# Conv operands in PSUM, stages split, new orders, and 18 gated products on GpSimd in a two-layer conv and expert kernel

## What was changed

- **18 products to GpSimd.** Of the 80 gated products of layer 0 (one per up-step), the 18 in `BY_POOL` are made by GpSimd: ScalarE copies the second bank into the new SBUF tile `second_h` (`hc`, two buffers), and GpSimd multiplies silu and copy (`hp`). Six of the 18 have 256 columns (steps 4, 9, 14, 20, 25, 30), twelve have 512.
- **Conv operands in PSUM.** `value_i`, `tanh_o`, `add_w`, `add_h` are gone: silu of the input and the row inputs are written back into bank I, their turned copy into bank F, tanh of the output gate into bank O. The two scans along rows read bank I, those along columns bank F, `og` reads bank O. A scan still reads its factors from SBUF. F and I are freed by the scans along columns (`sc`), O by `og`.
- **Scans of 512 columns.** The zero columns between lines are gone; instead there are factors for each direction (`lam_fw`, `lam_rw`, `lam_fh`, `lam_rh`) with a zero at each line's first or last place. ScalarE makes them in two operations where it had one.
- **Normalising.** `NORM_BY_SCALAR` keeps units 2, 3, 4 only; VectorE normalises units 5 to 8, for norm a and norm e.
- **Stages split.** The steps of the statistics, of the choice of experts, of the doubled silu and of the exit are words of their own in `DVE_ORDER` with semaphores of their own, so that other work stands between them in place of `link`. It has 330 words for 264.
- **Buffers.** `HIDDENS` is 24 halves for 16. All five orders are new. In `SP_ORDER` the load of layer 1's conv weights comes first, and one store stands ahead of the gates of unit 7.

Counted in the new `PE_ORDER`, the banks of F, I and O of units 2 to 5 are taken again 9, 9, 6 / 8, 13, 6 / 11, 12, 4 / 11, 11, 7 up-steps after the product. `GT` of unit 8 stands behind the 106th of 112 up-steps; before it stood behind the 104th.

```diff
-NORM_BY_SCALAR = {"a": (2, 3, 4, 5, 6, 7, 8), "e": (2, 3, 4, 5, 6, 7, 8)}
-SILUS, HIDDENS, WEIGHTED = 3, 16, 2
+NORM_BY_SCALAR = {"a": (2, 3, 4), "e": (2, 3, 4)}
+SILUS, HIDDENS, WEIGHTED, COPIES = 3, 24, 2, 2
+BY_POOL = (4, 9, 14, 20, 25, 30, 35, 39, 43, 47, 51, 55, 59, 63, 67, 71, 75, 79)
...
-        FREED = {"za": s_z["a"], "ze": s_z["e"], "tf": s_tanh_f, "vi": s_value, "to": s_tanh_o, "y": s_conv,
+        FREED = {"za": s_z["a"], "ze": s_z["e"], "sc": s_scan_h, "og": s_gated, "y": s_conv,
...
+            def hidden_product(k):
+                n = sorted(BY_POOL)[k]
+                m = STEPS_OF[0][n]
+                c = columns_of(STEP[m][0])
+                pool.wait_ge(s_silu, n + 1)
+                pool.wait_ge(s_second, k + 1)
+                wait_down(pool, m)
+                nc.gpsimd.tensor_tensor(hidden_of(m), silu_h[:, n % SILUS, 0:c], second_h[:, k % COPIES, 0:c],
+                                        ALU.mult).then_inc(s_hid0_pool, 1)
...
+            def copy_second(k):
...
+                act.wait_ge(s_upb, m + 1)
+                if k >= COPIES:
+                    act.wait_ge(s_hid0_pool, k - COPIES + 1)
+                nc.scalar.activation(second_h[:, k % COPIES, 0:c], bank("U", m, 1)[:, 0:c], ACT.Copy).then_inc(s_second, 1)
...
-                nc.scalar.activation(by_image(body(lam_w, u), u), square(tanh_f, u), ACT.Copy, bias=0.5,
-                                     scale=0.5).then_inc(s_lam_w, 1)
+                lambdas(lam_fw, u, slice(1, SEQ), square(tanh_f, u))
+                lambdas(lam_rw, u, slice(0, SEQ - 1), square(tanh_f, u)).then_inc(s_lam_w, 1)
...
-                nc.scalar.activation(turned(body(add_h, u), u), by_image(body(add_w, u), u),
-                                     ACT.Copy).then_inc(s_add_h, 1)
+                nc.scalar.activation(turned(bank("F", u), u), square(bank("I", u), u), ACT.Copy).then_inc(s_add_h, 1)
...
-                nc.vector.scalar_tensor_tensor(by_image(body(add_w, u), u), square(tanh_f, u), 1.0, square(value_i, u),
-                                               ALU.subtract, ALU.mult).then_inc(s_add_w, 1)
+                nc.vector.scalar_tensor_tensor(t, tanh_f[:, 0:c], 1.0, t, ALU.subtract, ALU.mult).then_inc(s_add_w, 1)
...
-                    nc.vector.tensor_tensor_scan(fwd[:, 0:end], lam[:, 0:end], add[:, 0:end], 0.0, ALU.mult, ALU.add)
+                    nc.vector.tensor_tensor_scan(fwd[:, 0:c], lam_f[:, 0:c], add[:, 0:c], 0.0, ALU.mult, ALU.add)
...
-                nc.vector.scalar_tensor_tensor(gated[:, 0:c], tanh_o[:, 0:c], 1.0, gated[:, 0:c],
+                nc.vector.scalar_tensor_tensor(gated[:, 0:c], bank("O", u)[:, 0:c], 1.0, gated[:, 0:c],
```

More of the change, by code:

```diff
@@ L41 @@
[L41 to L50, removed]
@@ L112 @@
 PAIR = [(u, q) for u in range(len(UNITS)) for q in range(EXPERTS[layer(u)] // 2)]
-STEPS_0 = sum(1 for u, _ in STEP if layer(u) == 0)
+STEPS_OF = [[n for n, (u, _) in enumerate(STEP) if layer(u) == l] for l in range(LAYERS)]
 def pairs_before(u):
@@ L150, in residents, with by_pool_before @@
     first, end = images(u)
-    return [v for v in range(SECOND) if images(v)[0] < end and images(v)[1] > first]
+    return [v for v in range(len(UNITS)) if layer(v) == 0 and images(v)[0] < end and images(v)[1] > first]
+def by_pool_before(n):
+    return sum(m < n for m in BY_POOL)
 def chunk(pair):
@@ L507, in store_rows @@
             def store_rows(v):
-                u = SECOND + v
+                u = [u for u in range(count) if layer(u)][v]
                 first, end = images(u)
@@ L514, in _ @@
             played(SP_ORDER, {"in1": second_in, "up1": second_up, "gates": broadcast_gates, "store": store_rows})
-            sp.wait_ge(s_out, 16 * (count - SECOND))
+            sp.wait_ge(s_out, 16 * sum(layer(u) for u in range(count)))
         @block.gpsimd
@@ L548, in pads @@
             def pads(_):
-                for t in (lam_w, lam_h, add_w, add_h):
-                    last = nc.gpsimd.memset(t[:, 0:SCAN:PAD], 0.0)
+                for t in (lam_fw, lam_fh):
+                    nc.gpsimd.memset(t[:, 0:TOK:SEQ], 0.0)
+                for t in (lam_rw, lam_rh):
+                    last = nc.gpsimd.memset(t[:, SEQ - 1:TOK:SEQ], 0.0)
                 last.then_inc(s_pads, 1)
@@ L587, in sum_rows @@
                     pool.wait_ge(s_heads, u)
-                nc.gpsimd.tensor_tensor(square(gated, u), by_image(body(fwd_w, u), u), by_image(body(rev_w, u), u),
-                                        ALU.add).then_inc(s_sum_w, 1)
+                c = columns_of(u)
+                nc.gpsimd.tensor_tensor(gated[:, 0:c], fwd_w[:, 0:c], rev_w[:, 0:c], ALU.add).then_inc(s_sum_w, 1)
             def sum_columns(n):
@@ new lines, in aggregate, with make, spreads @@
+            def aggregate(n):
+                def make(u):
+                    dve.wait_ge(s_stats[n], u + 1)
+                    for k in range(tiles_of(u)):
+                        last = nc.vector.bn_aggr(moments[n][:, k, :], stats[n][:, k, :])
+                    last.then_inc(s_moments[n], 1)
+                return make
+            def spreads(n, eps):
+                def make(u):
+                    t = tiles_of(u)
+                    dve.wait_ge(s_moments[n], u + 1)
+                    if u:
+                        dve.wait_ge(s_rstd[n], u)
+                    nc.vector.tensor_scalar(spread[n][:, 0:t], moments[n][:, 0:t, 1], eps, None,
+                                            ALU.add).then_inc(s_spread[n], 1)
+                return make
@@ L948, in sum_columns @@
                 dve.wait_ge(s_scan_h, u + 1)
[L949 removed]
+                c = columns_of(u)
+                link(nc.vector.tensor_tensor(fwd_h[:, 0:c], fwd_h[:, 0:c], rev_h[:, 0:c], ALU.add))
                 dve.wait_ge(s_sum_w, u + 1)
[L951 removed]
+                nc.vector.tensor_tensor(square(gated, u), square(gated, u), turned(fwd_h, u),
                                         ALU.add).then_inc(s_sum_h, 1)
```

320 lines of the change are left out of this document (175 added, 145 removed).

## The program it belongs to

```
z    = layernorm(x)                       # over the 64 channels
i, o, f = split(z @ in_w + in_b)          # 3 x 64
lam  = sigmoid(f);  v = (1 - lam) * silu(i)      # widened to 32 x 2 x 2 = 128 channels
s    = scan_h(v) + flip(scan_h(flip v)) + scan_w(v) + flip(scan_w(flip v))
       # h_t = lam_t * h_(t-1) + v_t, along H and along W, both directions
out  = layernorm(sum_d(s * sigmoid(o))) @ out_w + out_b;   x = x + out
t    = layernorm(x);  gates = top-2 of softmax(t @ gate_w + gate_b)
x    = x + sum_e gates_e * expert_e(t)
```

## Where the time went without the edit

| | |
|---|---|
| median of 3 runs | 261.69 us (261.26 to 262.43) |
| the profiled execution | 262.96 us |
| its span (first to last instruction) | 261.1 us |
| mean granted TensorE clock | 0.961 |

### One profiled run, no edit

How to read it: one execution, slowest core, us unless ns; L and a number is a source line. 1 busy time by engine, 2 the same in 40 slices (tenths; PEclk the granted TensorE clock), 3 DMA queues, 4 the chain that set the end, 5 groups by cost and what they waited for, 6 DMA issues and landing times.

```text
span 261.1 us, 3879 instructions
## 1 busy us (share of the span) xinstructions
PE 217.1 (83%) x1013; PEld 134.5 (52%) x1013; DVE 219.8 (84%) x591; ACT 166.8 (64%) x392; POOL 162.6 (62%) x182
## 2 busy tenths in 40 slices
PE   0843887698999797999799888779698998989992
PEld 0633854477676545665355446246445636465441
DVE  3988899999999899999999999999986979517033
ACT  3572887279447375546486547789679986684570
POOL 3565589658558642776738989657657787704232
PEclk9999999599799997799999999999799999999999
DMA  3790015855205900049100950000520070052621
GB/s 113 156 227 12 1 33 134 171 87 127 38 1 115 203 13 0 0 105 204 21 0 7 216 107 1 1 0 0 124 43 0 4 161 3 1 120 47 144 57 40
DMA packets 20210, 18.52 MB, mean 71 GB/s; under 512 B 5703, under 2 KB 15069, under 8 KB 20189
## 3 DMA queue, kind: packets, MB, share of 16 engines
q1 hardware_dynamic: 20168, 18.28, 33.9%
q10 hardware_dynamic: 20, 0.00, 0.0%
HBM read 17.56 MB, written 0.72 MB: 70 GB/s over the span
## 4 chain that ended last, share of the span: by engine, by line
PE 36%; DVE 31%; issue 14%; POOL 10%; ACT 7%; DMA 1%; POOLq 1%; DVEq 0%; ACTq 0%
PE bank L1059 12%; PE bank L1060 10%; PE bank L1166 8%; POOL total L619 5%; DVE hidden L1005 5%; PE bank L1063 4%; DVE weighted L1024 3%; DVE rev_h L942 2%; ACT hidden L782 2%; ACT norm_e L661 2%; DVE rows L967 1%; DVE rev_w L942 1%; DVE shift_a L893 1%; DVE fwd_h L941 1%; DVE best_at L990 1%
## 5 line engine op out<-in xcount | busy, mean ns | idle before, releaser
L1059 PE MATMUL bank<-tok_z,up_hi 128*128 128x512 f32 (+1 forms) x224 | 91.3, 414 | 6.6 <-DVE rows L967 1.4
L1060 PE MATMUL bank<-tok_z,up_lo 128*128 128x512 f32 (+1 forms) x224 | 84.4, 381 | 0.0
L619 POOL TENSOR_TENSOR total<-total,weighted 128x512 f32<-128x512 f32 (+1 forms) x47 | 58.5, 1245 | 22.0 <-DVE weighted L1027 12.3
L1166 PE MATMUL bank<-hidden,down 128*64 128x512 f32 (+1 forms) x288 | 64.2, 571 | 3.1 <-DVE hidden L1005 2.0
L1059 PEld LDWEIGHTS bank<-tok_z,up_hi 128*128 128x128 f32 x224 | 45.7, 204 | 31.1 <-issue 12.7
L773 ACT ACTIVATE silu_h<-bank 128x512 f32<-128x512 f32 (+1 forms) x80 | 40.2, 513 | 25.4 <-PE bank L1060 19.2
L1060 PEld LDWEIGHTS bank<-tok_z,up_lo 128*128 128x128 f32 x224 | 46.0, 205 | 5.4
L782 ACT ACTIVATE hidden<-bank,expert_bias 128x512 f32<-128x512 f32 x64 | 40.5, 689 | 8.6 <-PE bank L1060 8.4
L1005 DVE TENSOR_TENSOR hidden<-silu_h,bank 128x512 f32<-128x512 f32 (+1 forms) x80 | 42.8, 567 | 0.5 <-PE bank L1060 0.5
L1166 PEld LDWEIGHTS bank<-hidden,down 128*64 128x64 f32 x288 | 18.3, 141 | 36.1 <-issue 22.1
L1024 DVE TENSOR_TENSOR weighted<-bank,gates_b 128x512 f32<-128x512 f32 (+1 forms) x35 | 19.6, 574 | 0.4 <-POOL total L619 0.4
(11 more groups left out here) (126 smaller groups left out, 392.6 us busy)
## 6 DMA issues: line engine op xcount, KB each, us to landing
gates_b<-gates_dram SPq DMA_DIRECT2D x12, 512.0 KB, 6.3
gates_b<-gates_dram SPq DMA_DIRECT2D x6, 1024.0 KB, 9.8
up_raw<-in_L_ffn_w_dram SPq DMA_DIRECT2D x8, 192.0 KB, 4.5
up_raw<-in_L_ffn_W_dram SPq DMA_DIRECT2D x2, 512.0 KB, 6.3
up_raw<-in_L_ffn_w_dram SPq DMA_DIRECT2D x4, 128.0 KB, 2.8
down<-in_L_ffn_w_dram SPq DMA_DIRECT2D x1, 512.0 KB, 7.6
down<-in_L_ffn_W_dram SPq DMA_DIRECT2D x1, 512.0 KB, 7.8
out_dram<-rows SPq DMA_DIRECT2D x4, 128.0 KB, 4.1
```

The lines of the kernel that those rows point to most:

```text
L619: nc.gpsimd.tensor_tensor(t, t, weighted[:, n % WEIGHTED, 0:c], ALU.add).then_inc(s_sum, 1)
L1059: nc.tensor.matmul(dst, hi, z, start=True, stop=False)
L1060: return nc.tensor.matmul(dst, lo, z, start=False, stop=True)
L1166: last = nc.tensor.matmul(t[k * D:(k + 1) * D, 0:c], w, hidden_of(first + k, j), start=(j == 0), stop=(j == l))
```

## Measured

The kernel now needs 7.0% less time.

The changed kernel takes 243.35 us (median of four runs, 243.23 to 243.52); the kernel before took 261.58 us in the same session. The ratio is 0.930, interval 0.928 to 0.932: 18.3 us less. The forecast was 245 us. The profiled execution took 243.33 us, its span is 241.2 us, the mean granted clock 0.967.

A forecast was written before the change was run, and what follows sets the result against it. It took VectorE to bound the 160 us body (96% busy), with TensorE and short chains setting the 81 us tail; body -15, head +1 and tail -3 gave -17 us, 245 us on the median, range 239 to 251 us.

The forecast's parts named there:

- (a): VectorE in the body: 18 gated products moved to GpSimd take 9.2 us off VectorE.
- (b): VectorE in the body: PSUM operands end its standstill while GpSimd reads SBUF, 2.29 us per large unit, -11.4 us.
- The surcharge for PSUM: VectorE in the body: extra time for scans from or writes into PSUM, taken as 0, bounds 0 and +3 us.
- (c): VectorE in the body: scans of 512 columns instead of 544 save 1.4 us.
- (d): VectorE in the body: norm a of units 5 and 6 comes from ScalarE, 0 to +6 us, taken +1.5.
- (e): VectorE in the body: split stages can win at most its 5.9 us of idle time; put at 0.
- up to 5 us go again: GpSimd in the body: of 128.6 us, up to 5 us go because it no longer stands still for scans.
- The rival of the banks: TensorE in units 2 to 6: too few free banks, five stalls of 4.6 us, +23 us, 268 us; chance 0.10.
- GpSimd's queue taking half back: Products delay GpSimd's short-chain work in nine units, +8 us, 253 us; chance 0.19 with like cases.
- Norms that collide: Moved norms on VectorE meet GpSimd, 0.74 instead of 0.27 us each; chain +3 to 6 us, 249; no separate chance.
- Better than the sum: TensorE, fed steadily, stays at the higher clock: body 139 us, tail -5, 236 us; chance 0.10 with beyond.
- The rest: Tail after the body: shorter chain of turned copy, gated, shift and norms, -3.5 us; taken -3, bounds -5 and 0.

The follow-up runs named there:

- b1: The changed kernel with all 80 gated products on VectorE, none on GpSimd, and ScalarE's copies for them gone; 257.1 us.
- a1: The changed kernel with silu of the input, row inputs and their turned copy in SBUF tiles again, orders as changed; 261.9 us.
- b3: The changed kernel with the norms of units 5 to 8 on ScalarE again; 246.9 us.
- c2: The changed kernel with statistics, moments and spreading of each norm together in VectorE's order, at the last one's place; 245.9 us.
- c3: The changed kernel with the five parts of the choice of experts together in VectorE's order, at the first one's place; 248.3 us.
- b4: The changed kernel with the split statistics and choice of experts each in one piece at the first part's place, some moments overwritten; 255.7 us.
- b2: The changed kernel with conv operands in SBUF tiles again and all 80 gated products on VectorE; 271.2 us.
- d2: The changed kernel with the row inputs in a SBUF tile and only their turned copy in PSUM; 252.79 us.
- d1: The changed kernel with only the turned copy of the row inputs in a SBUF tile, silu and row inputs in the bank; 251.95 us.

## Looking back

### Why the forecast held, and where it did not

**The sum.** 17 us were forecast (body -15, head +1, rest -3), 18.3 measured. By milestones it was -16.8, +3.2 and -6.3, in sum -19.9, the difference of the spans of the two profiled executions; the one of before was above its median. The body is right. Head and rest are each off by 2 to 3 us, just outside their own bounds (0 to +3, -5 to 0), to opposite sides: that they nearly cancel is luck.

**(a) Products.** 9.2 us of VectorE forecast and 9.2 measured (b1). Their worth in run time, 13.7 us, is more: I had not asked what TensorE waits for behind a late product.

**(b) Standstill.** 2.29 us per large unit forecast: scans 1.41, row inputs 0.58, `gated` 0.30. In a1 the scans of the seven large units take 12.3 us more, 1.8 a unit, and the row inputs 1.0 us, 0.14 a unit; the rest of the 18.5 us is the doubled silu (1.6), the small units and the norms. `gated` fell by the 0.30 forecast (a1 did not touch it). So the scans are worth more than I took and the row inputs less: they took 1.27 us before and 0.83 in a1. Before, they were also written into lines 17 columns apart; whether that or fewer meetings make the difference wasn't tested. The surcharge for PSUM is none: 1.19 to 1.21 us, row inputs in the bank 0.69. Here the step was right, and it carries the change: without it nothing is gained (a1).

**(c), (d).** A scan of 512 columns takes 0.07 us less than one of 544 alone, as counted. The eight groups of norms cost VectorE 7.9 us in all (b3), 1.0 each; I took 0.75 for each of the first two. Against the kernel before the exchange is nearly even: the norms take 12.6 us for 3.5, but the `shift` operations, which took 10.5 us for 14 of four elements, take 1.0 us for the six that are left, 0.16 each. I had counted only two that go.

**(e) Splits at 0.** This step failed, and mostly outside the body for which I worked it out. In the body the bound of 5.9 us was kept: it is 2.7 us longer in c2, 0.9 in c3 and 4.9 even in b4. But inside the bound I took 0 without a reason, and for the rest, where VectorE has some 30 us of idle time, the sum has no term for the splits at all. There c3 loses 6.6 us in its profile, by a wait of TensorE and the clock behind it. That fits the 3.3 us by which the rest came out better than forecast; it isn't shown to be their cause.

**GpSimd.** This term was mis-sized: "up to 5 us go again" was 21.5. GpSimd's total was to be near 180 us and is 160.4; a1, with the same products, has 181.9. Small operations count too: `spread_b`, four elements, took 0.77 us before and takes 0.21. The earlier trace rows show why I missed it: I read the 1.03 us that VectorE lost in the meeting, and took GpSimd's 1.60 for 1.29 beside it for small. It was small because that addition began only 0.52 us ahead of the end of the scan that it met first; one that begins early in a scan loses most of the scan's length. Meetings are paid by both, each time by the one that comes second.

**ScalarE.** 18 copies at 0.600 and 0.381 us, 9.5 for 10.8. The factors along columns cost twice 1.06 us, the upper bound:

```profile
L725 ACT ACTIVATE lam_fh<-tanh_f 128x480 f32<-128x480 f32 x7 | 7.4, 1059 | 0.0
...
L754 ACT ACTIVATE bank<-bank 128x512 f32<-128x512 f32 x7 | 4.2, 602 | 0.0
```

The turned copy, 1.09 us from SBUF to SBUF in a1, takes 0.60 within PSUM, so much came back. ScalarE stayed under its cover: 99.1 of 136 us.

**TensorE.** 93% in the body and clock 0.95, as forecast. The rival of the banks needed waits of 4.6 us in each of five units. The waits of TensorE between 24 and 160 us show one of that size. It isn't for a bank but for the conv's result, and it ends at 24.55 us, before the first silu of the experts:

```profile
PE bank L1188 <- DVE gated L998: 5.9, 1, 5.9
PE bank L1130 <- DVE parts_e L952: 3.9, 2, 2.5
```

**The other rivals.** GpSimd's queue taking half back: silu waits 1.0 us for GpSimd's product in the whole run. Norms that collide: 0.365 and 0.384 us in the mean, between the 0.27 and 0.74 of the earlier trace rows, and the move gains 3.6 us instead of costing 3 to 6. Better than the sum: the rest went beyond its -5, the body did not reach -21, and the granted clock stayed at 0.95.

**The rest.** I summed 3.5 us from four rows of the chain and took 3. The norms alone are 3.6 (b3). From 200 to 233 us the chain after is TensorE's matmuls without a stage between them, where the earlier trace rows had scans, shifts and norms:

```profile
204.72 1.87 PE bank L1234 x8
...
209.67 3.58 PE bank L1234 x16
...
229.92 3.61 PE bank L1234 x16
```

**What stays open.** Each part was priced by taking it out under orders written for the whole. The prices (18.7, 13.7, 7.0, 3.6) sum to 43 us for a gain of 18.3, so they are no shares. b2 says that the remainder without both is 9 us worse than the kernel before; whether its two further ScalarE operations a unit, its banks or its orders make that and the lower clock wasn't isolated. Orders written anew for a1 or b1 might lose less. No run beat the changed kernel. The low clock from 40 to 50 us (0.54) stands in it still, and has been left alone.

### What to carry to other kernels

Look for pairs of engines whose instructions have two durations in the trace. Where both run at once and one source can be moved to PSUM, both become short: here 18.5 us of VectorE's and 21.5 us of GpSimd's busy time, for 18.7 us of run time. Count both columns in a forecast. Moving work to the second engine of such a pair pays fully only after that (13.7 against 8.7 us here). And where an engine takes its work in a fixed order, ask of each stage what stands behind it and who waits for that. Do it stretch by stretch: a bound from the idle time of one stretch says nothing about the next.

### What the hardware showed beyond that

- A meeting of a scan with GpSimd's operations lengthens both engines' work, to 2.25 us from 1.19 and to 2.22 and 2.18 from 1.28. Over the run of a1 the two columns grow by 18.5 and 21.5 us: neither side was spared, for whole instructions take turns and the one that comes second stands (a1 above).
- ScalarE's turned copy takes 0.602 us from bank to bank, 0.601 from SBUF to bank (d2), 1.043 from bank to SBUF (d1) and 1.086 from SBUF to SBUF (a1). Reading SBUF turned costs 1.06 us for 480 columns, against 0.608 for the plain order. So it was writing or reading turned in SBUF that was slow; reading in plain order and writing turned into a bank was not.
- A VectorE operation may read and write the same bank at 0.69 us for 512 columns, the time of a `gated` from SBUF alone.
